# Attention stage of a decoder layer: x1 and x2 written once, the second norm from the first one's moments, key norm weights applied in the transposed copies, softmax over the two chosen experts

## The diff under test

- x1 and x2 are written once each, straight into `rows`, with a constant tile index.
- The rows of z1 are half as large (`woutT` is scaled by 0.5, and x is added once). VectorE reads the projection from PSUM itself, so ScalarE's `attn_o` falls away. One GpSimd `rstd` of two columns gives both 1/std of z1 and, with another epsilon, the factor that makes `l_hat` from z1, so the moments of x1 are not computed.
- GpSimd writes `c_hat` and `l_hat`. Its four row operations for gain and bias are gone: gain and bias are now per-partition scale and bias of ScalarE's copies out of the transposes. ScalarE writes `lT_hi` as well, a third copy.
- The key rows for the weighting come from two new transposes of `kvT` on TensorE and one new ScalarE copy of 256 columns into `kv_rows`, which replaces four VectorE copies.
- The gate takes the two largest logits and their exponentials alone.
- The context is loaded by one DMA for each tile and not two.

```diff
-                        rstd(mv_z1[:, p2, 1:2], ve_z1[:, p2], rs_z1[:, p2], eps_ln, z1_moments, up + 3, z1_eps, z1_rstd, up + 2)
+                        rstd(mv_z1[:, p2, 1:2].to_broadcast([P, 2]), ve_z1[:, p2], rs_z1[:, p2], eps_x1, z1_moments, up + 3, z1_eps, z1_rstd, up + 2)
+                    if k == 1 and on(up, 3):
+                        pool.wait_ge(in_rstd, up + 4)
+                        nc.gpsimd.tensor_scalar(c_hat[:, p3], c_raw[:, p3], mv_in[:, p3, 1, 0:1], rs_in[:, p3, 1:2],
+                                                ALU.subtract, ALU.mult).then_inc(c_hat_done, 1)
                     if k == 1 and on(up, 2):
-                        rstd(mv_x1[:, p2, 1:2], ve_x1[:, p2], rs_x1[:, p2], eps_ln, x1_moments, up + 3, x1_eps, x1_rstd, up + 2)
-                    if k == 2 and on(up, 2):
-
...
+                        pool.wait_ge(z1_rstd, up + 3)
+                        nc.gpsimd.tensor_scalar(l_hat[:, p2], z1[:, p2], mv_z1[:, p2, 0:1], rs_z1[:, p2, 1:2],
+                                                ALU.subtract, ALU.mult).then_inc(l_hat_done, 1)
                     if k == 2 and on(up, 3):
                         rstd(ss_qk[:, p3], se_qk[:, p3], rs_qk[:, p3], eps_l2, sq_done, 2 * up + 8, qk_eps, qk_rstd, up + 3)
...
-                    if k == 0 and on(up, 2):
-
-                        act.wait_ge(wo_ps, up + 3)
-                        act.wait_ge(qk_rstd, up + 3)
-                        nc.scalar.activation(attn_o[:, p2], A_O, ACT.Copy, scale=rs_qk[:, p2, 0:1]).then_inc(attn_done, 1)
...
-                        act.wait_ge(lmax_done, t - 2)
-                        nc.scalar.activation(gexp[:, p3], logits[:, p3], ACT.Exp, bias=lmax[:, p3, 0:1],
-                                             accum_out=gsum[:, p3, 0:1]).then_inc(gexp_done, 1)
+                        act.wait_ge(neg_top_done, t - 2)
+                        nc.scalar.activation(gexp[:, p3], top[:, p3, 0:2], ACT.Exp, bias=neg_top[:, p3, 0:1],
+                                             accum_out=den[:, p3, 0:1]).then_inc(gexp_done, 1)
...
-                        nc.scalar.activation(kvT[:, c, 1:3], KVT[:, 0:P].rearrange("p (b s) -> p b s", b=BT), ACT.Copy).then_inc(kvT_done, 1)
-                        nc.scalar.activation(kvT[:, c, 0:4:3], KVT[:, P:2 * P].rearrange("p (b s) -> p b s", b=BT), ACT.Copy).then_inc(kvT_done, 1)
+                        l_part, c_part = (KVT[:, i * P:(i + 1) * P].rearrange("p (b s) -> p b s", b=BT) for i in range(2))
+                        nc.scalar.activation(kvT[:, c, 0:4:2], l_part, ACT.Identity, scale=g_lat[:, 0:1],
+                                             bias=b_lat[:, 0:1]).then_inc(kvT_done, 1)
+                        nc.scalar.activation(lT_hi[:, c // 2, c % 2], KVT[:, 0:P], ACT.Identity, scale=g_lat[:, 0:1],
+                                             bias=b_lat[:, 0:1]).then_inc(kvT_done, 1)
+                        nc.scalar.activation(kvT[:, c, 1:4:2], c_part, ACT.Identity, scale=g_ctx[:, 0:1],
+                                             bias=b_ctx[:, 0:1]).then_inc(kvT_done, 1)
+                    if k == 1 and on(t, 2):
+                        act.wait_ge(kv_ps, t + 3)
+                        act.wait_ge(t_ps, count(4 * (t - 1)))
+                        nc.scalar.activation(kv_rows[:, (t + 2) % KV_RING], KV_BACK.rearrange("p (b d) -> p b d", b=BT),
+                                             ACT.Copy).then_inc(kv_done, 1)
...
+            nc.vector.tensor_scalar(g_lat[:], g_lat[:], (1 + EPS_LN) ** -0.5, None, ALU.mult).then_inc(g_lat_set, 1)
...
-                    nc.vector.tensor_scalar(c_hat[:, p3], c_raw[:, p3], mv_in[:, p3, 1, 0:1], rs_in[:, p3, 1:2],
-                                            ALU.subtract, ALU.mult).then_inc(c_hat_done, 1)
...
-                    dve.wait_ge(attn_done, up + 3)
-                    nc.vector.scalar_tensor_tensor(z1[:, p2], x_raw[:, p2], 2.0, attn_o[:, p2], ALU.mult, ALU.add).then_inc(z1_done, 1)
...
-                    nc.vector.tensor_scalar(x1s[:, p2], z1[:, p2], mv_z1[:, p2, 0:1], rs_z1[:, p2, 0:1],
+                    nc.vector.tensor_scalar(rows[:, up + 2], z1[:, p2], mv_z1[:, p2, 0:1], rs_z1[:, p2, 0:1],
                                             ALU.subtract, ALU.mult).then_inc(x1_done, 1)
-                    nc.vector.tensor_scalar(rows[:, one(up + 2), :], z1[:, p2:p2 + 1], mv_z1[:, p2, 0:1], rs_z1[:, p2, 0:1],
-                                            ALU.subtract, ALU.mult).then_inc(x1_kept, 1)
-
...
-                def latent_norm():
-                    dve.wait_ge(x1_rstd, up + 3)
-                    nc.vector.tensor_scalar(l_hat[:, p2], x1s[:, p2], mv_x1[:, p2, 0:1], rs_x1[:, p2, 0:1],
-                                            ALU.subtract, ALU.mult).then_inc(l_hat_done, 1)
-
...
-                    for b in range(BT):
-                        own, other = slice(b * S, (b + 1) * S), slice((1 - b) * S, (2 - b) * S)
-                        nc.vector.tensor_copy(kv_rows[own, p1, b], l_rows[own, (c + 1) % 4]).then_inc(kv_kept, 1)
-                        nc.vector.tensor_copy(kv_rows[other, p1, b], c_rows[other, (c + 1) % 4]).then_inc(kv_kept, 1)
-
 
                 def split_latents():
                     c3 = (c + 3) % 4
                     pair, l = c3 // 2, c3 % 2
-                    whole = kvT[:, c3, 1:3].rearrange("p b s -> p (b s)")
-                    dve.wait_ge(kvT_done, 2 * t + 8)
-                    nc.vector.tensor_scalar(l_upper[:, l].bitcast(I32), whole.bitcast(I32), HI_BITS, None,
-                                            ALU.bitwise_and).then_inc(l_upper_done, 1)
-                    dve.wait_ge(l_upper_done, t + 4)
-                    nc.vector.tensor_copy(lT_hi[:, pair, l], l_upper[:, l]).then_inc(lT_done, 1)
-                    nc.vector.tensor_tensor(lT_lo[:, pair, l], whole, l_upper[:, l], ALU.subtract).then_inc(lT_done, 1)
+                    dve.wait_ge(kvT_done, 3 * t + 12)
+                    nc.vector.tensor_tensor(lT_lo[:, pair, l].rearrange("p (b s) -> p b s", s=S), kvT[:, c3, 0:4:2],
+                                            lT_hi[:, pair, l].bitcast(F32).rearrange("p (b s) -> p b s", s=S),
+                                            ALU.subtract).then_inc(lT_done, 1)
...
-                def gate_max():
+                def gate_top():
                     dve.wait_ge(logits_done, t - 2)
-                    nc.vector.tensor_reduce(lmax[:, p3], logits[:, p3], axis=AX.X, op=ALU.max, negate=True).then_inc(lmax_done, 1)
-
...
+                    nc.vector.max(top[:, p3], logits[:, p3]).then_inc(top_done, 1)
+
+                def gate_shift():
+                    dve.wait_ge(top_done, t - 2)
+                    nc.vector.tensor_scalar(neg_top[:, p3], top[:, p3, 0:1], -1.0, None, ALU.mult).then_inc(neg_top_done, 1)
 
...
-                    nc.vector.max_index(top_at[:, p3], top[:, p3], gprob[:, p3]).then_inc(top_at_done, 1)
-                    nc.vector.tensor_tensor(den[:, p3], top[:, p3, 0:1], top[:, p3, 1:2], ALU.add).then_inc(den_done, 1)
+                    nc.vector.max_index(top_at[:, p3], top[:, p3], logits[:, p3]).then_inc(top_at_done, 1)
 
                 def gate_ids():
                     dve.wait_ge(top_at_done, t - 2)
                     nc.vector.tensor_copy(top_atf[:, p3], top_at[:, p3, 0:2]).then_inc(atf_done, 1)
-                    dve.wait_ge(den_done, t - 2)
-                    nc.vector.scalar_tensor_tensor(den_g[:, p3], den[:, p3], 0.0, den[:, p3], ALU.is_equal,
-                                                   ALU.add).then_inc(den_g_done, 1)
+
+                def gate_inverse():
+                    dve.wait_ge(gexp_done, t - 2)
+                    nc.vector.reciprocal(den_i[:, p3], den[:, p3]).then_inc(den_i_done, 1)
...
-                    gate_max()
+                    gate_top()
                 if on(up, 3):
                     in_hats()
+                if on(t, -3):
+                    gate_shift()
...
-                        pe.wait_ge(attn_done, up + 3)
+                        pe.wait_ge(z1_done, up + 3)
                         nc.tensor.transpose(A_XT, x_hat[:, p3], ident[:]).then_inc(xT_ps, 1)
+                    if k == 1 and on(t, 2):
+                        pe.wait_ge(logits_done, count(min(t - 2, NT)))
+                        for b in range(BT):
+                            last = nc.tensor.transpose(KV_BACK[:, b * D:(b + 1) * D],
+                                                       kvT[:, (t + 2) % 4, 2 * b:2 * b + 2].rearrange("p n s -> p (n s)"), ident[:])
+                        last.then_inc(kv_ps, 1)
                     if k == 3 and on(up, 2):
-                        pe.wait_ge(kv_done, 2 * up + 6)
+                        pe.wait_ge(l_hat_done, up + 3)
+                        pe.wait_ge(c_hat_done, up + 3)
                         pe.wait_ge(u_done, count(4 * t + 12))
-                        nc.tensor.transpose(KVT[:, 0:P], l_rows[:, c], ident[:])
```

(79 more changed lines are left out.)

68 lines of the change are left out of this document (12 added, 56 removed).

## The computation

```python
x = layernorm(x + (attn(x) + x))             # x1; attn: linear attention with rotary, no gain or bias in this norm
l = layer_norm(x,   ln2_g, ln2_b)            # latents: a second norm, of x1
c = layer_norm(ctx, ln1_g, ln1_b)            # context
kv_in = concat([c, l], axis=1)               # 128 key rows for each sequence, 16 heads of 64
w = softmax((l @ Wq) . (kv_in @ Wk)) ;  y = (w @ (kv_in @ Wv)) @ Wo
x = layernorm(x + y)                         # x2
p = softmax(x @ Wg + bg); keep the two largest of 8, divide by their sum; 8 experts (FFN); layernorm
```

## Where the time went without the edit

| what | before |
|---|---|
| time, median of 3 (us) | 1605.08 (1603.6 to 1609.28) |
| the profiled execution's own time (us) | 1608.02 |
| its span (us) | 1606.1 |
| granted TensorE clock, mean over the span | 0.95 |
| granted TensorE clock from 200 to 1200 us | 1.00 |
| busy in those 1000 us: PE, DVE, ACT, POOL (us) | 954.79, 893.38, 667.59, 651.68 |
| one period, `l_hat` at 611.13 to `l_hat` at 629.55 (us) | 18.42 |

### Profiler output for the unedited kernel

How to read it: one execution, slowest core, us unless ns; L and a number is a source line. 1 busy time by engine, 2 the same in 40 slices (tenths; PEclk the granted TensorE clock), 3 DMA queues, 4 the chain that set the end, 5 groups by cost and what they waited for, 6 DMA issues and landing times.

```text
span 1606.1 us, 37699 instructions
## 1 busy us (share of the span) xinstructions
PE 1419.6 (88%) x10381; PEld 1226.2 (76%) x10381; DVE 1335.3 (83%) x5130; ACT 976.1 (61%) x3763; POOL 966.3 (60%) x1485
## 2 busy tenths in 40 slices
PE   5589999999999999999999999999999399999940
PEld 4378888788888788887788887888888299999940
DVE  4468898989889988889988888988877578888868
ACT  2256666666666666666666666666666156556535
POOL 2445666666666666666666666666654335555568
PEclk6599999999999999999999999999999789999975
DMA  3000000000000000000000000000000378778857
GB/s 86 10 8 8 16 15 16 15 17 16 17 16 15 15 17 17 15 17 14 15 17 18 15 16 15 16 15 18 11 10 12 95 223 246 243 236 250 240 140 205
DMA packets 89610, 96.57 MB, mean 60 GB/s; under 512 B 12137, under 2 KB 75756, under 8 KB 89282
## 3 DMA queue, kind: packets, MB, share of 16 engines
q1 hardware_dynamic: 69714, 71.97, 15.5%
q0 software_dynamic: 8896, 17.20, 3.2%
q10 hardware_dynamic: 10800, 5.06, 1.2%
HBM read 71.88 MB, written 23.35 MB: 59 GB/s over the span
## 4 chain that ended last, share of the span: by engine, by line
DVE 40%; PE 23%; ACT 17%; issue 12%; DMA 3%; POOL 2%; SPq 1%; DVEq 0%; ACTq 0%; POOLq 0%
ACT probs L619 16%; DVE neg_max L764 8%; DVE pT L776 5%; PE ps_u L1416 4%; PE ps_t L1416 3%; DVE k_pick L821 3%; DVE l_hat L868 3%; DVE x1s L851 2%; DMA f_x<-x_rows 2%; DVE turned L807 2%; DVE yT L831 2%; PE ps_s L1262 2%; PE ps_o L1275 1%; PE ps_a L1378 1%; PE ps_t L1295 1%
## 5 line engine op out<-in xcount | busy, mean ns | idle before, releaser
L619 ACT ACTIVATE probs<-ps_s,neg_max 128x128 f32<-128x128 f32 x1024 | 362.6, 366 | 387.7 <-DVE neg_max L764 387.7
L505 POOL TENSOR_TENSOR probs_n<-probs,inv_sum 128x512 f32<-128x512 f32 x256 | 265.1, 1036 | 140.3 <-DVE inv_sum L770 138.4
L1262 PEld LDWEIGHTS ps_s<-kvT,u_sb 128*128 128x128 f32 x2048 | 255.5, 192 | 50.5 <-issue 48.0
L1262 PE MATMUL ps_s<-kvT,u_sb 128*128 128x128 f32 x2048 | 281.1, 280 | 0.0
L1295 PE MATMUL ps_t<-pT,kv_rows 128*128 128x512 f32 x512 | 263.2, 596 | 0.8 <-DVE pT L776 0.8
L1275 PE MATMUL ps_o<-value_w,tT 128*128 128x128 f32 x2048 | 260.6, 275 | 2.5 <-ACT tT L630 2.2
L1275 PEld LDWEIGHTS ps_o<-value_w,tT 128*128 128x128 f32 x2048 | 244.7, 192 | 4.3 <-ACT tT L630 4.3
L567 POOL DMA_INDIRECT y_rows<-wvT,f_id x144 | 144.1, 1001 | 131.9 <-DVE wvT L1176 106.6
L517 POOL DMA_INDIRECT x_rows<-routed,pos_i x128 | 136.8, 1069 | 132.6 <-DVE pos_i L1000 101.3
L619 ACT ACTIVATION_READ_ACCUMULATOR probs<-ps_s,neg_max 128x1 f32 x1024 | 207.6, 203 | 0.0
L1310 PE MATMUL ps_u<-lT_hi,score_hi 128*128 128x256 f32 x512 | 188.4, 368 | 8.6 <-ACT u_sb L660 6.3
(11 more groups left out here) (246 smaller groups left out, 3463.3 us busy)
## 6 DMA issues: line engine op xcount, KB each, us to landing
u_sb<-in_expert_w SPq DMA_DIRECT2D x45, 578.0 KB, 4.8
tT<-in_expert_w SPq DMA_DIRECT2D x27, 578.0 KB
f_x<-x_rows SPq DMA_DIRECT2D x72, 130.0 KB, 2.9
tT<-y_rows SPq DMA_DIRECT2D x32, 256.0 KB, 3.7
x_raw<-in_x SPq DMA_DIRECT2D x64, 64.0 KB, 1.8
c_raw<-in_ctx_in SPq DMA_DIRECT2D x128, 32.0 KB, 2.1
out<-u_sb ACTq DMA_DIRECT2D x16, 256.0 KB, 3.0
y_rows<-wvT,f_id POOLq DMA_INDIRECT x144
```

The lines of the kernel that those rows point to most:

```text
L505: nc.gpsimd.tensor_tensor(probs_n[:, sl], probs[:, sl], inv_sum[:, sl, :].rearrange("p (u o) -> p u o", o=1).to_broadcast([P, UP, P]), ALU ...
L619: last = nc.scalar.activation(probs[:, sl, j], ps_s[sl][:, j * P:(j + 1) * P], ACT.Exp, bias=neg_max[:, sl, j:j + 1], accum_out=sums[:, sl ...
L1262: last = nc.tensor.matmul(ps_s[sl][:, j * P:(j + 1) * P], u_sb[:, c // 2, BT * p + b, h:h + 2].rearrange("p h s -> p (h s)"), kvT[:, c, 1 ...
```

## Measured

Change in run time: -1.6%.

The changed kernel takes 1579.2 us, median of 4 runs (1578.15 to 1581.24), beside 1605.27 us for the kernel before on the same chip; the ratio is 0.9841 (0.9827 to 0.9855), a gain of 1.6%. The profiled execution took 1579.21 us, its span is 1577.4 us.

The account below looks back on a forecast made before the run. It took TensorE's wait for VectorE's key product, at the end of a latency chain, as the bound. Net 0.4 us times 60 periods, 24 us, plus 3 us for fill and drain, took 1605 to 1578 us, range 1556 to 1602.

Parts of the forecast that it names:

- What bounds the kernel: Near each period's end TensorE waits 0.79 us for VectorE's key product; VectorE's savings buy about that, at most about 1 us.
- The chain behind the unit-3 scores: From unit-3 scores through row maximum and key pick to the product: 0.5 to 0.7 us of idle time a period goes.
- the earlier row maximum: Unit-3 row maximum, no longer behind VectorE's 0.70 us latent norm, comes forward by about 0.3 us.
- the key pick, freed from a late GpSimd: Key pick, held up by GpSimd's softmax scaling late behind the row operations, may gain 0.2 us without them.
- The two transposes: Two more transposes on TensorE cost 0.22 us a period.
- Net of a period: Attention periods, some 60 at full load: 0.4 us gained in each, 24 us in all.
- Start and end: Lighter fill and drain of the pipeline may give 3 us more.
- The forecast's way to a slower time: VectorE's chain stays as long; GpSimd's new norms or the copied key rows stall TensorE: about 1618 us, slower at chance 0.10.

Follow-up runs that it names:

- the long norm chain put back: Changed kernel with the second norm's own moments of x1 and GpSimd's four row operations back, results to spare tiles: 1641.39 us, ratio 1.0223.
- the loads enlarged again: Changed kernel with four 64 KB broadcast loads added on GpSimd's queue and each tile's context in two transfers again: 1587.98 us, ratio 0.9893.

## Review

### Why the prediction was right in its total, and where its terms were off

**Main cause of the outcome.** The kernel gained 26 us, 1605.27 to 1579.2. The main cause is that GpSimd's four row operations (gain and bias of the latents and the context, 1.9 us a period) are gone. In each full period they stood between the unit-2 softmax scaling and the query and key root, behind which the unit-3 scaling starts, and VectorE's key pick, for whose product TensorE waits, ends only with that scaling. With these row operations alone taken out of the kernel before, VectorE's operations unchanged, the period fell from 18.456 to 18.223 us and the time to 0.9915 of that of the kernel before, 16 us; the whole change gives 18.234 us and 0.9841. With the row operations and the second norm's own moments put back, the changed kernel took 1641.39 us at 19.135 us a period, with the moments alone 1584.32 us at 18.267 us. In a full period the rest of the change comes to nothing: the latent norm that left VectorE brings the unit-3 maximum 0.19 us forward, and the two added transposes cost 0.22 us. Beyond the periods there is the start: the first row maximum comes 12.1 us earlier, 6.3 us with the row operations alone taken out.

**What bounds the kernel: right.** The prediction said that TensorE loses time mainly in the wait for the key product, 0.79 us a period, and that VectorE's savings buy only that. The wait fell to 0.53 us and the period by 0.22 us, while VectorE went from 89% to 71% busy. With pick and product moved ahead of the unit-3 inverse sum, all work kept, the changed kernel took 1543.82 us: the chain set the period. With the new gate alone, 0.68 us of VectorE work a period less, the kernel before became slower, 1612.7 us.

**The chain behind the unit-3 scores: mechanism right, size too large.** The prediction gave 0.3 us to the earlier row maximum, for the latent norm that left VectorE, and 0.2 us to the key pick, freed from a late GpSimd. That makes 0.5 us; it expected 0.5 to 0.7 us, and its net gain needs 0.62 us, for which it named no source beyond the two. Measured from the unit-3 scores to the query transpose it was 0.39 us (5.32 to 4.93). The maximum came forward by 0.19 us: it can start 1.09 us after the start of the scores and had started after 1.28 us. The part behind it shrank by 0.20 us. With the row operations alone taken out, the latent norm still on VectorE, that later part shrank by 0.23 us and the maximum did not move (0.01 us), so each of the two causes acts where the prediction put it. One thing it left out: 0.08 us of the 0.23 us came from VectorE's own small operations, which take longer beside the row operations.

**The two transposes: right.** 0.22 us a period was forecast; doubled at their place they cost 0.221 us a period, and 1592.37 us in all. Two transposes added behind the unit-3 scores cost nothing in the period (18.228 us), so the price is that of the place.

**Net of a period: mis-sized.** 0.4 us times 60, 24 us, was forecast. It was 0.222 us, 14.0 us over 63 periods, of 15.2 us between the first and the last row maximum. Of the 0.222 us, 0.39 less 0.22 explain 0.17 us; where the other 0.05 us come from stays open.

**Start and end: mis-sized the other way.** 3 us was forecast for fill and drain. It was 12.1 us ahead of the first row maximum and 1.4 us behind the last. In the first periods there is no softmax work yet beside the norm chain: with the long norm chain put back the first row maximum came at 80.3 us, in the changed kernel at 71.6 us. Of the 12.1 us, 2.1 lie ahead of the first transpose of the normed x (20.6 to 18.5 us), where the loads are smaller, and 10.0 between it and the first maximum (63.1 to 53.1 us). With the long norm chain put back the second stretch was 60.5 us, with the loads enlarged again 56.3 us. There a part is TensorE's clock: from 50 to 60 us it was granted 0.50 before and 0.80 after. How the 10.0 us divide between a shorter chain and an earlier full clock stays open.

That 1578 us came within 1.2 us of the result is luck. The periods gained 15.2 us and not 24, start and end 13.5 us and not 3, and the two errors cancelled. By the two spans the gain is 28.7 us and by the medians 26.1 us, since the profiled execution of the kernel before was the slowest of its four, so single microseconds mean nothing here.

**The forecast's way to a slower time** was that GpSimd's new norms or the wait for the copied key rows stall TensorE, about 1618 us. It did not come: from 200 to 1180 us the trace shows TensorE waiting for the key product alone, and GpSimd has 2.08 us free ahead of the unit-3 scaling. That room is used up soon: with GpSimd's row operations and the moments back beside the new norms the kernel took 1641.39 us.

### What to carry to other kernels

Before counting what an engine loses in work, follow the chain from the last common point (here the unit-3 scores) to the wait, and on each engine ask what stands ahead of the operation that the chain needs: 1.9 us off GpSimd, at 65% busy, shortened the period by 0.233 us, and 0.68 us off VectorE, at 89% busy, lengthened it by 0.115 us. The key pick takes 0.22 us alone and 0.5 to 1.0 us where another engine holds it: where an operation's duration varies like that, compare its end with the ends on the other engines. Work on a busy engine is priced by its place, too: two transposes cost 0.22 us a period ahead of the unit-3 scores and nothing behind them.

### What the runs showed of the hardware that was not expected

- VectorE's 128x2 key pick (an SBUF input, a per-partition scalar) takes 222 ns when no GpSimd operation runs, and up to 1.01 us when GpSimd's 1.03 us scaling begins just before it. It ended 0.03 us after the scaling in the kernel before, in the changed one and in the one with the new gate alone (618.62 and 618.59 us). With the pick moved ahead, the next small operation on VectorE (`pos_sel`, 128x16, two SBUF inputs) stands beside the scaling and takes 0.64 us, where it takes 0.16 us in the changed kernel; it too ends 0.03 us after the scaling. The row write of x1, 128x128, takes 688 ns beside the scaling, that of x2 338 ns without it.
- It goes the other way round, too. At 32.55 us of the changed kernel, while VectorE splits the score weights with three large operations, GpSimd's 128x128 latent norm takes 3.97 us; later it takes 0.78 to 0.80 us.
- Less VectorE work made the kernel slower: 1.0035 (1.0019 to 1.0052) with the new gate alone, and VectorE's busy time did not fall (892.5 and 893.4 us of 1000), as the operations that were left took longer.
